# TensorE multiplies tiles of ones ahead of the stages of an eight-layer network

## The chip, the cores and the metric

The kernel runs on one core of a Trainium2 chip. The metric is the device time of one execution in microseconds (us). A core has TensorE for matrix products (PE; its weight loads are listed apart, as PEld), VectorE (DVE), ScalarE (ACT), GpSimd (POOL), and SyncE (SP), which here only issues DMAs. Each engine runs its own instruction list in order. Engines wait for one another on semaphores.

## The reference, cut to what matters

A stream `x` of 32 sequences of 128 tokens with 128 features goes through four pairs of an attention layer and a feed-forward layer, and each layer adds its result to the stream. The four attentions read a context of 128 tokens with 96 features per sequence. Their heads differ: 16 heads of 8 in the first and the third (the third masks queries by a padding mask), one head in the second, eight in the fourth.

The feed-forward layers are mixtures of experts. The first (GELU, 8 experts, one for each token) and the third (gated, 8 experts; its layer holds also a causal self attention of 16 heads, with rotary positions and a gate) and the fourth (plain products) send each token to experts that a router picks. The second has 15 experts and one shared one, and all experts are computed for every token. Every layer norms its input:

```
def _layernorm(x, axis=-1, eps=1e-05):
    m = jnp.mean(x, axis=axis, keepdims=True)
    v = jnp.var(x, axis=axis, keepdims=True)
    return (x - m) / jnp.sqrt(v + eps)
```

## The kernel before

The stream stays in SBUF as `X`, in 8 groups of 4 sequences (RING = 4). Nine stages follow one another, and each engine works through the list `phases`, so that its instructions of one stage all stand behind those of the stage ahead:

- a0, the first attention, with the routing of the first experts between its steps; then f0, the first experts, on 23 blocks of 256 tokens each
- a1, the second attention (one head); then f1, the 15 + 1 dense experts
- a2, the third attention, and b2, the causal self attention, with the routing of the third experts between its steps; then f2, those experts on 23 blocks
- a3, the fourth attention, with routing; then f3, the last experts, on blocks that are fixed ahead

a0, a2 and b2 are built by `attention16`, a1 by `attention1`, a3 by `attention8`, f1 by `experts`, and f0, f2 and f3 by `routed`. Each has a function `tensor(e)` that issues TensorE's part of the stage. It begins with `before(e)`, a wait for the end of the stage ahead (its last addition into `X`), then waits for weights (`sem(p + "weights")`) and constants (`consts_ready`).

An attention is a pipeline over the 32 sequences. In step i it works on several sequences at once, each at another place: the norm and its transpose (`pe_hT`, L404, and L1052 and L1264 in the other two builders) are the first, the projections (`pe_qkv`, L412, L415, L416) the next, then scores, softmax, values and output. In the first steps of a stage only the first places have work: this is the pipeline's fill. At the end of a stage the reverse holds.

In a stage of routed experts the rows of tokens, sorted by expert, lie in device memory as `hs`. POOL scatters them there at the end of the routing. SP waits for the semaphores `s_scat` of the scatters, and then loads the blocks `tok` (L2081). TensorE turns a block (`T_`, L2173), and multiplies by the weights (`z`, L2184 to L2186, and `y`, L2202). Ahead of the first block it sums the counts of tokens per expert (L2209), with a tile of ones in bf16, `ones_b`.

In f1 `prologue` turns the first group (`prep`, L1601) and computes its router's products (`logits`, L1609). `body` then runs over the experts: `z` (L1621 to L1623), `y` (L1642), and the router's weights, turned (`bias`, L1652).

In a3, POOL sets two arrays to zero ahead of the stage's first step (L1464 and L1465, semaphore `s_pad`), and TensorE waits for them. PSUM is one tensor `PS` of eight banks of 512 columns; bank 0 belongs to the scores or to the first product of each stage.

`ones_b` is set by VectorE near the end of its list of constants, and counted by `bf_ready`.

Of the kernel before, what the change touches and what calls it, by code (L numbers as in the profile page):

```python
# [22 lines left out]
B, T, D, C = 32, 128, 128, 96  # L23
RING = 4
GROUPS = B // RING
# [9 lines left out]
HR = 4  # L35
# [29 lines left out]
def unrolled(last):  # L65

    def tick(t):
        return lambda lag: Item((t - lag) // RING, (t - lag) % RING) if 0 <= t - lag < B else None
    for t in range(B + last):
        yield tick(t)  # L70


def build(nc, a, out):
    ctx = ExitStack()
    with ctx:
# [105 lines left out]
        zeroed, zeroed_last, bf_ready = sem("zeroed"), sem("zeroed_last"), sem("bf_ready")  # L181
        lgD, located = sb("lgD", [T, 2, RING, 16]), sb("located", [T, RING, 16])
        squares, ssq = sb("squares", [T, D]), sb("ssq", [T, 2, RING])
        N_BF = 3
        ones = sb("ones", [T, T])
        minus_ones = sb("minus_ones", [T, T], F32R)
        hT4 = sb("hT4", [D, 2, RING * T])
# [51 lines left out]
        S_ps, ST_ps = PS[:, 0:2, :], PS[:, 2:4, :]  # L239
        TP = [PS[:, 4, :], PS[:, 5, :]]  # L240
        FR, OB = PS[:, 6, :], PS[:, 7, :]

        x_dram = a["x"].rearrange("(g s) t d -> t g s d", s=RING)
        out_dram = out.rearrange("(g s) t d -> t g s d", s=RING)
# [64 lines left out]
        def attention16(p, before, kind, post=None):  # L309
            at = counted_from(dict(reached))  # L310
# [211 lines left out]
                m.then_inc(s_out, 1)  # L522

            def tensor(e):
                before(e)
                e.wait_ge(s_pad, at(s_pad, n_pad))
                e.wait_ge(sem(p + "weights"), 16 * n_loads[p[:2]])
                e.wait_ge(consts_ready, N_CONSTS)
                if post:
                    e.wait_ge(bf_ready, N_BF)  # L530
                if causal:
                    for item in unrolled(last):
                        if it := item(L):
                            pe_turn(e, it)
                        if it := item(L + 2):
                            pe_scoresT(e, it, 0)
                        if post:
                            pe_post_route(e, item)
                        if it := item(L + 3):
                            pe_values(e, it, 0)  # L540
                        if it := item(L + 1):
                            pe_stack_k(e, it)
                        if it := item(L):
                            pe_scores(e, it, 0)
                        if it := item(L + 1):
                            pe_stack_q(e, it)
                        if it := item(L + 3):
                            pe_values(e, it, 1)
                        if post:
                            pe_post_turn(e, item)  # L550
                        if it := item(F):
                            pe_hT(e, it)
                        if it := item(L):
                            pe_scores(e, it, 1)
                        if it := item(G):
                            pe_gate(e, it)
                        if it := item(L + 2):
                            pe_scoresT(e, it, 1)
                        if it := item(F):
                            pe_qkv(e, it)  # L560
                        if it := item(O):
                            pe_out(e, it)
                else:
                    for item in unrolled(last):
                        if it := item(L):
                            pe_turn(e, it)
                        if it := item(L + 1):
                            pe_stack_k(e, it)
                            pe_stack_q(e, it)
                        if post:  # L570
                            pe_post_route(e, item)
                        if it := item(L + 3):
                            pe_values(e, it, 0)
                        if it := item(L):
                            pe_scores(e, it, 0)
                        if post:
                            pe_post_turn(e, item)
                        if it := item(F):
                            pe_hT(e, it)
                        if it := item(L + 2):  # L580
                            pe_scoresT(e, it, 0)
                        if it := item(L + 3):
                            pe_values(e, it, 1)
                        if it := item(F):
                            pe_qkv(e, it)
                        if it := item(O):
                            pe_out(e, it)
                        if it := item(L):
                            pe_scores(e, it, 1)
                        if it := item(L + 2):  # L590
                            pe_scoresT(e, it, 1)
# [430 lines left out]
        def attention1(p, before, pre=None):  # L1022
# [24 lines left out]
            def tensor(e):  # L1047
# [30 lines left out]
                def pe_values(it):  # L1078
                    e.wait_ge(s_pT, at(s_pT, it.n + 1))
                    if due(it.n):  # L1080
                        e.wait_ge(s_done, at(s_done, it.n))
                    e.matmul(OB[:, 0:T], pT1[:, it.s, :], v1[:, it.s, :], start=True, stop=True).then_inc(s_av, 1)
                before(e)
                e.wait_ge(sem(p + "weights"), 16 * n_loads[p[:2]])
                e.wait_ge(consts_ready, N_CONSTS)
                for item in unrolled(5 + lead):
                    if it := item(5 + lead):
                        pe_values(it)
                    if it := item(2 + lead):
                        pe_qkv(it)  # L1090
                    if it := item(4 + lead):
                        pe_pT(it)
                    if it := item(3 + lead):
                        pe_scores(it)
                    if it := item(1 + lead):
                        pe_hT(it)
# [105 lines left out]
        def attention8(p, before, pre=None, post=None):  # L1202
# [36 lines left out]
            def tensor(e):  # L1239
# [101 lines left out]
                def pe_out(it):  # L1341
                    issued["out"] += 1
                    e.wait_ge(s_oT, at(s_oT, it.n + 1))
                    for t in range(4):
                        m = e.matmul(OB[:, 0:D], oT8[:, it.s % 2, t * T:(t + 1) * T], w[p + "wo"][:, t, :],  # L1345
                                     start=(t == 0), stop=(t == 3))
                    m.then_inc(s_out, 1)
                before(e)
                e.wait_ge(sem(p + "weights"), 16 * n_loads[p[:2]])
                e.wait_ge(consts_ready, N_CONSTS)  # L1350
                e.wait_ge(s_pad, at(s_pad, 2))
                if post:
                    e.wait_ge(bf_ready, N_BF)
                for item in unrolled(last):
# [189 lines left out]
        def experts(p, before, E, tiles, kind, top_k, source, shared=False):  # L1544
# [48 lines left out]
            def tensor(e):  # L1593
# [79 lines left out]
                    m.then_inc(s_loc, 1)  # L1673

                def prologue():
                    prep(0, 0)
                    logits(0, 0)
                    if kind == "linear":
                        positions(0)

                def body(g, b, more):
                    for x in range(n_exp + 1):
                        if x < n_exp:
                            for t in range(per_e):
                                z(g, b, x * per_e + t)
                        if x == TURN and more:
                            prep(g + 1, 1 - b)
                        if x == LOGITS and more:
                            logits(g + 1, 1 - b)
                        if kind == "linear" and x == ROUTE + 1 and more:  # L1690
                            positions(g + 1)
                        if x >= 1:
                            y(g, b, x - 1)
                        if b2 is not None and x == 1:
                            bias(g, b)
                    if b2 is not None:
                        bias_rows(g, b)
                groups(e, prologue, body)


# [295 lines left out]
        def routed(p, before, E, tiles, kind, source, rows, rows_zero, turn_place, route_place, fixed=False):  # L1996
# [169 lines left out]
            def tensor(e):  # L2166
# [40 lines left out]
                if not fixed:  # L2207
                    e.wait_ge(s_sel, at(s_sel, GROUPS))
                    e.matmul(CNT[:, 0:E], ones_b[:, :], selc[:, GROUPS % 2, RING, 0:E], start=True, stop=True)\  # L2209
                     .then_inc(s_cnt, 1)  # L2210
                for t in range(J + 2):
                    if t < J:
                        T_(t)
                    if NZ and 0 <= t - 1 < J:
                        z(t - 1)
                    if 0 <= t - 2 < J:
                        y(t - 2)


            n = [0]  # L2220
# [454 lines left out]

        @block.vector
        def _(e):
            e.memset(neg_half[:], -0.5).then_inc(consts_ready, 1)
            e.memset(vx[:], 0.0).then_inc(consts_ready, 1)
            e.memset(ones[:], 1.0).then_inc(consts_ready, 1)  # L2680
# [9 lines left out]
                e.tensor_copy(dst[:].rearrange("p (j t) -> p j t", j=4),  # L2690
                              causal_in[:, i, :].unsqueeze(1).broadcast_to([T, 4, T])).then_inc(consts_ready, 1)
            e.tensor_scalar(half_bgate[:], w["b2_bgate"][:], 0.5, None, ALU.mult).then_inc(consts_ready, 1)
            e.memset(ones_b[:], 1.0).then_inc(bf_ready, 1)
            e.tensor_copy(earlier_b[:], earlier[:]).then_inc(bf_ready, 1)
            e.tensor_copy(region[:], regions[:, 0, :]).then_inc(bf_ready, 1)
            for p in phases:
# [114 lines left out]
```

## Time and profile before

| | us |
|---|---|
| median of 3 runs | 1831.16 (1830.19 to 1835.32) |
| profiled execution, span from its first to its last instruction | 1828.9 |
| PE busy | 1480.1 (81%) |
| DVE busy | 1300.8 (71%) |
| ACT busy | 975.6 (53%) |
| POOL busy | 855.7 (47%) |

The profile gives its execution's span alone. What lies around it is not recorded, and the median of the runs is 2.26 us above it. Busy times overlap, as the engines run side by side. The granted clock is the share of full speed at which TensorE's clock ran: it has two levels here, 1.00 (2.4 GHz) and 0.50 (1.2 GHz).

### The profile page before, as it was taken

The page shows a single profiled execution, that of the slowest core. Times are in us where ns is not written, and L with a number is a line of the kernel's source. Part 1 is how long each engine was busy: PE and PEld are TensorE (multiplying, and loading weights), DVE is VectorE, ACT ScalarE, POOL GpSimd, SP SyncE. Part 2 cuts the span into 40 slices and gives each one's busy share as a digit, 9 for nine tenths or more (in the row PEclk, how much of TensorE's full clock was granted, in tenths as well). Part 3 has the DMA queues.
Part 4 walks back from the last instruction along what each step waited for, and adds up shares of the span by engine and source line. Part 5 has one row for each costly group of instructions (what it writes and reads, how often), then busy time and mean ns, then how long its engine had stood idle before and what let it go on. Part 6 is the DMA issues. An engine that isn't in the chain of part 4 may idle for free. (4 is left out here: it accounts for less than half of the span.)

```text
span 1828.9 us, 37607 instructions
## 1 busy us (share of the span) xinstructions
PE 1480.1 (81%) x11614; PEld 1149.2 (63%) x11614; DVE 1300.8 (71%) x4152; ACT 975.6 (53%) x2017; POOL 855.7 (47%) x1432
## 2 busy tenths in 40 slices
PE   5999948966998998888885888888666999999830
PEld 3666638955777777555553555555466898888630
DVE  4999952267877776688875888888555688887522
ACT  2888835556343333577772877788433444444310
POOL 2456653375100000233325777898545555665426
PEclk9999978989899999699995999999878899999975
DMA  6777126611000000000000000000075000000043
GB/s 209 239 259 249 42 68 207 184 49 37 1 2 1 1 1 1 7 9 9 9 3 1 1 2 1 6 9 7 23 208 174 14 14 14 20 21 18 25 141 89
DMA packets 60977, 108.56 MB, mean 59 GB/s; under 512 B 11716, under 2 KB 49749, under 8 KB 59989
## 3 DMA queue, kind: packets, MB, share of 16 engines
q1 hardware_dynamic: 54644, 93.67, 16.3%
q0 software_dynamic: 6144, 12.60, 2.3%
q8 instruction: 92, 1.51, 0.3%
q14 instruction: 97, 0.79, 0.1%
HBM read 89.72 MB, written 52.17 MB: 78 GB/s over the span
## 5 line engine op out<-in xcount | busy, mean ns | idle before, releaser
L717 DVE TENSOR_REDUCE parts<-PS 128x8 fp32r<-128x1024 f32 x192 | 234.2, 1220 | 42.8 <-PE PS L463 38.7
L955 ACT ACTIVATE P<-PS 128x1024 f32<-128x1024 f32 x192 | 198.3, 1033 | 67.3 <-PE PS L478 67.2
L932 ACT CAST qS<-PS 32x512 fp32r<-32x512 f32 x384 | 220.9, 575 | 8.3 <-PE PS L430 4.9
L1799 DVE SCALAR_TENSOR_TENSOR X<-PS,wt,X 128x128 f32 (+1 forms) x480 | 134.5, 344 | 46.2 <-PE PS L1642 39.9
L1931 ACT ACTIVATE P<-PS,w_f_b 128x512 f32<-128x512 f32 x128 | 88.0, 687 | 143.1 <-PE PS L1623 141.3
L279 POOL TENSOR_TENSOR ve<-mv,eps_t 128x1 f32<-128x1 f32 x160 | 31.7, 198 | 265.2 <-DVE mv L275 262.5
L1642 PEld LDWEIGHTS PS<-w_f_w,P 128*128 128x128 f32 x1024 | 129.6, 192 | 39.9 <-issue 28.0
L1642 PE MATMUL PS<-w_f_w,P 128*128 128x128 f32 x1024 | 141.5, 282 | 13.8 <-DVE X L1799 12.0
L430 PE MATMUL PS<-ident_r,parts 128*128 128x128 f32 x768 | 126.7, 293 | 30.2 <-issue 25.8
L478 PE MATMUL PS<-qS,kS 128*128 128x512 f32 x384 | 147.2, 438 | 1.0 <-ACT P L955 0.8
L430 PEld LDWEIGHTS PS<-ident_r,parts 128*128 128x128 f32 x768 | 105.8, 201 | 54.4 <-issue 43.2
L846 POOL TENSOR_TENSOR rrs<-rsq,neg_half 128x20 f32<-128x20 f32 x32 | 113.8, 3556 | 39.2 <-DVE rsq L647 39.0
L494 PE MATMUL PS<-P,vx 128*32 128x128 f32 x3072 | 127.1, 286 | 4.2 <-ACT P L955 4.2
L463 PE MATMUL PS<-kx,qT 32*128 32x512 f32 x384 | 101.1, 522 | 2.2 <-ACT qT L918 2.2
L494 PEld LDWEIGHTS PS<-P,vx 128*32 128x32 f32 x3072 | 74.7, 111 | 38.0 <-issue 26.2
L281 POOL TENSOR_TENSOR rstd<-ve,neg_half 128x1 f32<-128x1 f32 x160 | 89.7, 561 | 12.5
L827 POOL TENSOR_TENSOR parts<-qk,parts 128x128 fp32r<-128x128 f32 x192 | 83.9, 457 | 7.3 <-DVE parts L705 6.3
L1455 POOL TENSOR_TENSOR parts<-ident,mx 128x1024 fp32r<-128x1024 f32 x32 | 60.8, 1899 | 54.2 <-DVE mx L1394 54.2
L1854 POOL TENSOR_TENSOR ve<-mv,eps_t 128x4 f32<-128x4 f32 x8 | 1.6, 199 | 178.6 <-DVE mv L1710 178.6
L924 ACT CAST kS<-PS 128x512 fp32r<-128x512 f32 x96 | 56.8, 592 | 41.2 <-PE PS L430 41.2
L478 PEld LDWEIGHTS PS<-qS,kS 128*128 128x128 f32 x384 | 64.9, 196 | 21.4 <-ACT P L955 16.5
L1330 PE MATMUL PS<-P 128*128 128x128 f32 x512 | 70.0, 280 | 6.6 <-DVE lgD L2285 3.0
(303 smaller groups left out, 4283.7 us busy)
## 6 DMA issues: line engine op xcount, KB each, us to landing
P<-in_f_blob SPq DMA_DIRECT2D x12, 578.0 KB
Y<-in_f_blob SPq DMA_DIRECT2D x11, 578.0 KB
ctxT<-in_ctxT SPq DMA_DIRECT2D x128, 48.0 KB
tok<-hs SPq DMA_DIRECT2D x46, 128.0 KB, 3.1
hs<-yo SPq DMA_DIRECT2D x46, 128.0 KB, 4.0
P<-in_f_blob SPq DMA_DIRECT2D x12, 450.0 KB
Y<-in_f_blob SPq DMA_DIRECT2D x11, 450.0 KB
w_f_w<-in_f_w SPq DMA_DIRECT2D x2, 1024.0 KB, 5.6
```

The source lines that it names most:

```text
L281: q.tensor_tensor(rstd[:, it.s, :], ve[:, it.s, :], neg_half[:, 0:1], ALU.pow).then_inc(s_rs, 1)
L430: m = e.matmul(TP[which][:, g * T:(g + 1) * T], parts[:, it.s, which, 4 * g:4 * g + 4, :, :].rearrange("p h c d -> p (h c d)"), ident_r[:, ...
L463: m = e.matmul(S_ps[:, i, :], qT[r:r + 32, it.s, :], kx[r:r + 32, it.s % 2, :, :].rearrange("p j t -> p (j t)"), start=not causal, stop=True)
L478: m = e.matmul(ST_ps[:, i, :], kS[:, it.s % 2, g, :], qS[:, it.s % 2, g, :, :].rearrange("p j t -> p (j t)"), start=not causal, stop=True)
L494: m = e.matmul(OB[32 * g:32 * g + 32, pair * T:(pair + 1) * T], vx[:, it.s, 128 * j + 32 * g:128 * j + 32 * g + 32], P[:, it.s % 2, 4 * g ...
L717: e.tensor_reduce(parts[:, it.s, 0, 8 * half:8 * half + 8, 3, 0], S_ps[:, :, :].rearrange("p i (j t) -> p (i j) t", t=T), AXX, ALU.max)\
L846: e.tensor_tensor(rrs[:, :], rsq[:, :], neg_half[:, 0:n_heads], ALU.pow).then_inc(s_rs3, 1)
L932: m = e.copy(qS[r, it.s % 2, :, j, :], TP[0][r, :].rearrange("p (g t) -> p g t", g=4))
L955: e.activation(P[:, it.s % 2, 8 * half:8 * half + 8, :].rearrange("p h t -> p (h t)"), ST_ps[:, :, :].rearrange("p j n -> p (j n)"), ACT.E ...
L1642: m = e.matmul(YP[(n_steps * b + x) % 2][:, s * T:(s + 1) * T], lhs, w2[:, x, t * D:(t + 1) * D], start=(t == 0), stop=(t == tiles - 1))
L1799: m = e.scalar_tensor_tensor(out=X_s, in0=rows, scalar=wt[:, b, s, x:x + 1], in1=X_s, op0=ALU.mult, op1=ALU.add)
L1931: e.activation(gt[:, (x % 2) * tiles + t, :], ZP[i % 4][:, :], ACT.Gelu if kind == "gelu" else ACT.Relu, bias=b1[:, x, t:t + 1]).then_inc( ...
```

## The change

A helper `spin(e, bank, n)` issues n matrix products of `ones_b` with `ones_b`, repeated to 512 columns, into PSUM bank 0. Nothing reads the result: the next product of the stage overwrites it. `ones_b` is set by VectorE's first instruction instead of a late one, under a semaphore of its own.

- a0: 34 products before `before(e)`, as soon as the ones are there, and 8 behind the waits for weights and constants
- a2 and b2: 20 before `before(e)`, 8 behind the waits
- a1: 20 and 20
- a3: 20 before `before(e)`, 30 behind the wait for POOL's zeros
- f1: 10 ahead of the groups; in the prologue 8, then `prep`, 8, then `logits`, 10
- f0 and f2: behind the product of the counts TensorE waits for all scatters (`s_scat`), and then issues 18
- f3: none

```
@@ -181,7 +181,7 @@
-        N_BF = 3
+        N_BF = 2
@@ -240,6 +240,14 @@
+        ones_ready = sem("ones_ready")
+        def spin(e, bank, n):
+            for _ in range(n):
+                e.matmul(PS[:, bank, :], ones_b[:, :], ones_b[:, :].unsqueeze(1).broadcast_to([T, 4, T]),
+                         start=True, stop=True)
@@ -522,10 +530,16 @@
             def tensor(e):
+                if kind == "cross":
+                    e.wait_ge(ones_ready, 1)
+                    spin(e, 0, 34)
+                else:
+                    spin(e, 0, 20)
                 before(e)
                 e.wait_ge(s_pad, at(s_pad, n_pad))
                 e.wait_ge(sem(p + "weights"), 16 * n_loads[p[:2]])
                 e.wait_ge(consts_ready, N_CONSTS)
+                spin(e, 0, 8)
@@ -1080,9 +1094,11 @@
+                spin(e, 0, 20)
                 before(e)
                 e.wait_ge(sem(p + "weights"), 16 * n_loads[p[:2]])
                 e.wait_ge(consts_ready, N_CONSTS)
+                spin(e, 0, 20)
@@ -1345,10 +1361,12 @@
+                spin(e, 0, 20)
                 before(e)
                 e.wait_ge(sem(p + "weights"), 16 * n_loads[p[:2]])
                 e.wait_ge(consts_ready, N_CONSTS)
                 e.wait_ge(s_pad, at(s_pad, 2))
+                spin(e, 0, 30)
@@ -1673,8 +1691,11 @@
                 def prologue():
+                    spin(e, 0, 8)
                     prep(0, 0)
+                    spin(e, 0, 8)
                     logits(0, 0)
+                    spin(e, 0, 10)
@@ -1695,6 +1716,7 @@
+                spin(e, 0, 10)
                 groups(e, prologue, body)
@@ -2208,6 +2230,9 @@
+                    for b in range(HR):
+                        e.wait_ge(s_scat[b], at(s_scat[b], 16 * RING * GROUPS // HR))
+                    spin(e, 0, 18)
@@ -2675,6 +2700,7 @@
         def _(e):
+            e.memset(ones_b[:], 1.0).then_inc(ones_ready, 1)
             e.memset(neg_half[:], -0.5).then_inc(consts_ready, 1)
@@ -2690,7 +2716,6 @@
-            e.memset(ones_b[:], 1.0).then_inc(bf_ready, 1)
```

## Rows read from the trace of the kernel before

**Rows 1.** Spans and mean granted clocks by core.

```profile
core 0: 1828.9 us, clock 0.924
```

**Rows 2.** Windows: busy time and count of each engine, granted clock, DMA.

```profile
core 0: us, PE busy (x) PEld busy (x) DVE busy (x) ACT busy (x) POOL busy (x), PEclk, DMA share, GB/s
...
15.20:44.30 29.10, 22.75 (x80) 14.48 (x84) 16.33 (x33) 11.36 (x22) 7.12 (x18) 1.00 0.72 224
...
252.50:286.60 34.10, 9.03 (x46) 7.48 (x47) 10.97 (x54) 5.02 (x13) 17.21 (x20) 0.50 0.45 153
...
730.40:764.50 34.10, 28.10 (x111) 17.19 (x111) 19.48 (x45) 13.64 (x27) 7.61 (x21) 0.50 0.02 7
...
972.80:1003.40 30.60, 18.86 (x48) 10.29 (x48) 19.69 (x68) 9.94 (x26) 21.30 (x35) 0.50 0.00 1
```

**Rows 3.** Timeline of PE in a0: start, us, instruction, idle before and its releaser.

```profile
15.26 0.45 PE L404 MATMUL PS<-ident,h 128*128 128x128 f32 x1 [15.26 <-DVE h L288]
17.42 0.80 PE L415 MATMUL PS<-w_a_wq,hT 128*128 128x128 f32 x2 [1.72 <-ACT hT L942]
...
46.57 0.49 PE L415 MATMUL PS<-w_a_wq,hT 128*128 128x128 f32 x2 [0.22 <-ACT hT L942]
...
52.90 0.49 PE L415 MATMUL PS<-w_a_wq,hT 128*128 128x128 f32 x2 [0.38 <-ACT hT L942]
```

**Rows 4.** Timeline of PE in f1, 512-column products at full clock.

```profile
703.67 0.39 PE L1622 MATMUL PS<-kx,parts 128*128 128x512 f32 x1
703.90 0.39 PE L1623 MATMUL PS<-kS,parts 128*128 128x512 f32 x1
```

**Rows 5.** Timelines of SP's queue and of PE, start of f0 and f2.

```profile
275.82 5.85 SPq L2081 DMA_DIRECT2D tok<-hs  x6
280.92 1.12 PE L2173 MATMUL PS<-ident,tok 128*128 128x128 f32 x4 [18.71 <-DMA tok<-hs]
1335.82 5.83 SPq L2081 DMA_DIRECT2D tok<-hs  x6
1339.25 1.39 PE L2173 MATMUL PS<-ident,tok 128*128 128x128 f32 x4 [17.41 <-DMA tok<-hs]
```

**Rows 6.** Windows: the first work of a0, a1, f2 and a3.

```profile
15.20:22.40 7.20, 3.63 (x10) 1.81 (x10) 2.24 (x7) 1.81 (x3) 1.17 (x3) 1.00 1.07 297
...
372.90:378.40 5.50, 4.39 (x17) 3.52 (x17) 2.09 (x8) 1.44 (x6) 4.17 (x7) 0.50 0.16 37
...
1339.20:1344.70 5.50, 4.97 (x21) 4.17 (x22) 1.82 (x5) 3.33 (x6) 1.28 (x1) 0.50 0.33 96
...
1417.80:1425.20 7.40, 6.20 (x26) 5.54 (x26) 2.82 (x6) 2.01 (x4) 2.53 (x5) 0.50 0.07 18
```

**Rows 7.** Timeline of PE, end of f0 and start of a1.

```profile
359.61 3.74 PE L2202 MATMUL PS<-Y,vx 128*128 128x128 f32 x32
372.92 0.45 PE L1052 MATMUL PS<-ident,h 128*128 128x128 f32 x1 [9.58 <-DVE h L288]
```

**Rows 8.** Timeline of PE in f1, first turn of the router's weights.

```profile
467.04 0.60 PE L1652 MATMUL PS<-ident,wt 128*16 128x128 f32 x4 [1.97 <-DVE wt L1783]
```

**Rows 9.** Timeline of PE, ends and starts around a2 and b2.

```profile
725.54 1.12 PE L1660 MATMUL PS<-w_f_b,wT 16*128 16x128 f32 x8
731.03 0.45 PE L404 MATMUL PS<-ident,h 128*128 128x128 f32 x1 [4.37 <-DVE h L288]
967.01 0.48 PE L521 MATMUL PS<-ident,oT 128*128 128x128 f32 x1 [1.56 <-DVE oT L745]
972.84 0.45 PE L404 MATMUL PS<-ident,h 128*128 128x128 f32 x1 [5.35 <-DVE h L684]
```

**Rows 10.** Timelines of POOL and PE at the start of a3.

```profile
1412.80 1.10 POOL L1465 MEMSET P<- 128x1168 f32 x1
1417.80 0.45 PE L1264 MATMUL PS<-ident,h 128*128 128x128 f32 x1 [13.78 <-DVE h L288]
```

**Rows 11.** Windows: the last work of a0, ahead of the row at 252.50.

```profile
247.00:252.50 5.50, 3.42 (x49) 2.23 (x46) 2.76 (x13) 1.55 (x3) 3.75 (x10) 1.00 0.04 12
```

More of the change, by code:

```diff
@@ L183, in build @@
         squares, ssq = sb("squares", [T, D]), sb("ssq", [T, 2, RING])
-        N_BF = 3
+        N_BF = 2
         ones = sb("ones", [T, T])
@@ L241, in build, with spin @@
         FR, OB = PS[:, 6, :], PS[:, 7, :]
+        ones_ready = sem("ones_ready")
+        def spin(e, bank, n):
+            for _ in range(n):
+                e.matmul(PS[:, bank, :], ones_b[:, :], ones_b[:, :].unsqueeze(1).broadcast_to([T, 4, T]),
+                         start=True, stop=True)
         x_dram = a["x"].rearrange("(g s) t d -> t g s d", s=RING)
@@ L524, in tensor @@
             def tensor(e):
+                if kind == "cross":
+                    e.wait_ge(ones_ready, 1)
+                    spin(e, 0, 34)
+                else:
+                    spin(e, 0, 20)
                 before(e)
@@ L528, in tensor @@
                 e.wait_ge(consts_ready, N_CONSTS)
+                spin(e, 0, 8)
                 if post:
@@ L1082, in pe_values @@
                     e.matmul(OB[:, 0:T], pT1[:, it.s, :], v1[:, it.s, :], start=True, stop=True).then_inc(s_av, 1)
+                spin(e, 0, 20)
                 before(e)
@@ L1085, in tensor @@
                 e.wait_ge(consts_ready, N_CONSTS)
+                spin(e, 0, 20)
                 for item in unrolled(5 + lead):
@@ L1347, in pe_out @@
                     m.then_inc(s_out, 1)
+                spin(e, 0, 20)
                 before(e)
@@ L1351, in tensor @@
                 e.wait_ge(s_pad, at(s_pad, 2))
+                spin(e, 0, 30)
                 if post:
@@ L1675, in prologue @@
                 def prologue():
+                    spin(e, 0, 8)
                     prep(0, 0)
+                    spin(e, 0, 8)
                     logits(0, 0)
+                    spin(e, 0, 10)
                     if kind == "linear":
@@ L1697, in body @@
                         bias_rows(g, b)
+                spin(e, 0, 10)
                 groups(e, prologue, body)
@@ L2210, in tensor @@
                      .then_inc(s_cnt, 1)
+                    for b in range(HR):
+                        e.wait_ge(s_scat[b], at(s_scat[b], 16 * RING * GROUPS // HR))
+                    spin(e, 0, 18)
                 for t in range(J + 2):
@@ L2677, in _ @@
         def _(e):
+            e.memset(ones_b[:], 1.0).then_inc(ones_ready, 1)
             e.memset(neg_half[:], -0.5).then_inc(consts_ready, 1)
@@ L2692, in _ @@
             e.tensor_scalar(half_bgate[:], w["b2_bgate"][:], 0.5, None, ALU.mult).then_inc(consts_ready, 1)
-            e.memset(ones_b[:], 1.0).then_inc(bf_ready, 1)
             e.tensor_copy(earlier_b[:], earlier[:]).then_inc(bf_ready, 1)
```

## Prediction, on record before the changed kernel was run

> **What bounds the kernel now.** I read the core's line first. One core, a span of 1828.9 us, mean granted clock 0.924 [rows 1]. Full speed is 1.00, the other level 0.50, so TensorE's clock was at half for about (1 - 0.924) / 0.5 x 1828.9 = 278 us. PE is busy 81% of the span, more than any other engine, so what it does slowly may cost time.
>
> Next come the windows, to see where those 278 us lie and how full PE is there [rows 2]. They lie at the ends and the beginnings of stages. From 252.50 to 286.60 (the end of f0's routing) PE works 9.03 of 34.10 us: the clock is low because there is nothing to do, POOL and the DMAs set the time, and a faster PE gains little. f2 repeats this at 1310. From 730.40 to 764.50 (a2's fill) PE works 28.10 of 34.10 us and the clock stays at half: there PE sets the pace. b2's fill, from 972.80, has 18.86 of 30.60, and POOL 21.30. a0's fill shows 1.00 in its window [rows 2], but only because the view has no record of the clock ahead of 44.3. The timeline corrects that: the pair of projections at L415 takes 0.80 us at 17.42 and 0.49 us at 46.57 [rows 3]. So a0's fill too ran at half. A full clock saves 1 - 0.49/0.80 = 0.39 of PE's busy time.
>
> **What the change adds and what each part costs.** It adds no DMA and removes no work; the moved memset stands first on VectorE, whose first result TensorE wants only at 15.26 [rows 3], so it costs nothing. What it adds is PE time, and what it may bring is the full clock in the work behind it. Three prices are needed.
>
> (1) One product of ones: 128 x 512 products at full clock start 0.23 us apart, 703.67 to 703.90 [rows 4]. Double at half clock, 0.46. (The rows' operands are f32, the ones bf16; no row shows bf16 at this size. I take them as equal; if not, every burst below scales.)
>
> (2) The delay until the clock rises after PE starts. At f0's first block dense work starts at 280.92 and the half-clock stretch ends at 286.6; at f2's, 1339.25 and 1344.7 [rows 2, 5, 6]: 5.7 and 5.5 us. These starts have small gaps between transposes; the ones have none. I take 4 us, with 2 and 5.7 as ends. So n products that begin at half clock last 0.23 n + 0.5 x 4 = 0.23 n + 2.0 us (ends: 0.23 n + 1.0 and + 2.85).
>
> (3) What comes back: 0.39 of the PE busy time in the first work of the stage, where the clock then lasts.
>
> By stages:
>
> - **a0.** 42 products, 42 x 0.23 + 2.0 = 11.7 us, done ahead of the norm at 15.26 as VectorE starts at once [rows 3]; hidden. The first step has 3.63 us of PE work up to 22.40 [rows 6], 0.39 of it is 1.4. Other engines and the loads (DMA share 1.07) share that step, so -0.8; ends -1.4 and 0.
> - **f0.** The scatters have landed when SP issues the token loads, 275.82 [rows 5]. 18 products from there: 4.1 + 2.0 = 6.1, until 281.96, where the first turn began at 280.92: +1.0. The dense work until the clock rose had 4.97 us in f2's like window [rows 6], x 0.39 = 1.9 back. Net -0.9; ends -1.9 and 0.
> - **a1.** f0's last product ends at 363.35 at full clock [rows 7]. 40 x 0.23 = 9.2, until 372.55; the first turn came at 372.92. Hidden, with 0.37 to spare. PE works 4.39 of the next 5.50 us at half [rows 6]: 1.7 back, a little more later. POOL's gathers, 4.17 of the 5.50, may hold it. -2.0; ends -3.0 and 0.
> - **f1.** 36 products, among the steps of norm and router. They push the first expert's products back by some 2 us, but PE stands 1.97 us ahead of 467.04 for the router's weights, which come through VectorE [rows 8]. Hidden as long as the router's own products aren't late. -0.4 for a better clock; ends -1.5 and +2.0 (the cover gone).
> - **a2.** f1's last product ends at 726.66; 28 x 0.23 = 6.4, until 733.1; the first turn came at 731.03 [rows 9]. +2.1, all of it on the path: the norm of that sequence was ready. The first step, like a0's, gives 1.4 back. +0.7; ends 0 and +2.1.
> - **b2.** a2's last product ends at 967.49, at half clock as I take it (0.50 in the window right behind [rows 2]). 28 products last 6.4 + 2.0 = 8.4, until 975.9, against 972.84 [rows 9]: +3.1. The first step here is one turn of 0.45 and a pair of projections of about 1.2 (L415's 0.80 for 128 columns, 192 here): 1.65 x 0.39 = 0.6 back. +2.5; ends +1.4 and +4.0.
> - **f2.** Scatters landed at 1335.82; 6.1 us, until 1341.9, against 1339.25 [rows 5]: +2.7, and 1.9 back as in f0. +0.8; ends -0.3 and +1.7.
> - **a3.** The 20 ahead of the wait run in the idle 13.78 us and cost nothing; then PE stands again until POOL's memset ends at 1413.90 [rows 10], and the clock is low again, as in the rows. 30 products, 6.9 + 2.0 = 8.9, until 1422.8, where the first turn began at 1417.80 [rows 10]: +5.0. The first step has 6.20 us of PE work [rows 6], 2.4 back, and I allow 0.7 (a third of that) in the step behind it. +1.9; ends +0.9 and +2.8.
>
> Sum: -0.8 - 0.9 - 2.0 - 0.4 + 0.7 + 2.5 + 0.8 + 1.9 = +1.8 us. On the profiled span that is 1830.7. The median of the runs stands 2.26 above the span, which I leave: 1831.2 + 1.8 = 1833.0. All low ends at once give -5.8, all high ones about +13; as they are independent, the forecast's own range is 1828 to 1839.
>
> **Why the clock shouldn't last through the fills.** Ahead of the fall at 252.50, PE was busy 3.42 of 5.50 us, 62% [rows 11]. a0's fill has 22.75 us of PE work at half clock in 29.10 [rows 2]. At full clock that is 22.75 x 0.61 = 13.9, and with the others' time hardly shorter (25 us or so, by the full-clock step below) some 55%. That is no more than what was there before the fall. The change has no product within the steps that would fill them.
>
> **The rivals.**
>
> *The clock lasts.* The three fills of `attention16` hold what the bursts begin. For it: the steady steps that follow run at full clock, and they too have gaps. Against: rows 11. a0: four steps from 17.42 to 46.57 take 29.15 us, at full clock one takes 52.90 - 46.57 = 6.33 [rows 3], so 3.8 less, and 1.4 in the first: -5.2. a2's fill has as many steps: -5.0, with the burst's +2.1, -2.9. b2 is held by POOL (21.30): -1.3 and +3.1, +1.8. a1 at its end, -3.0; a3 +0.8; f0, f1 and f2 as above. Sum -5.2 - 0.9 - 3.0 - 0.4 - 2.9 + 1.8 + 0.8 + 0.8 = -9.0: 1822. Were PE the only bound, 0.39 of 22.75, 28.10 and 18.86, it would be lower still, about 1810.
> By the Trainium skill (TensorE: Matmul & The Clock Gate, Terms) the penalty is about the throttled time times 1 - K/N; with 278 us that gives, as an estimate, 139 us to win. The trace disagrees: 9.03 of 34.10 in the row at 252.50 is work, the rest is waiting.
>
> *The bursts only hold PE (the other side).* The clock rises, then falls again before the first steps gain, since they wait for ACT and DVE at every turn, or the time gained is eaten by those engines. Then each burst that ends behind the old first turn costs all it holds: f0 +1.0, f1 +1.0, a2 +2.1, b2 +3.1, f2 +2.7, a3 +5.0, +14.9: 1846. From about 40% of this the kernel is slower beyond the measurement. For it: b2's first step is mostly waiting. Against: f0's and f2's first blocks and a3's first step are dense, 4.97 of 5.50 and 6.20 of 7.40 [rows 6].
> The Trainium skill (same page, HAM oscillation) says that a wait between pieces of work brings the half clock back each time; a3's gap between its two bursts is such a place.
>
> *The ones don't raise the clock.* Then each product costs 0.46: f0 and f2 18 x 0.46 = 8.3, +3.2 and +4.9; b2 12.9, +7.5; a3 13.8, +9.9; a1 and a2, which begin at full clock, about +4 and +5; a0 about +4, no longer hidden; about +40: 1871. For it: nothing but that no row shows ones. Against: any dense products raised it at 286.6.
>
> **The chances.** About 0.3%, 5.5 us, is what a measurement of this kernel can tell from no change. The forecast 0.63, of it 0.04 faster, 0.52 same, 0.07 slower. The clock lasts: 0.20, all faster. Held only: 0.13, slower. No rise: 0.04, slower. So faster 0.24, same 0.52, slower 0.24. The range 1819 to 1843 leaves out the low part of the first rival (0.05), most of the second (0.09) and the third (0.04).
>
> **What the profile of the changed kernel would show.** Right: full clock from the first turn of f0, f2, a2, a3 on and half clock again within a0's, a2's and b2's fills, L415 going from 0.49 to 0.80 after a step or two; first turns some 2 us later in a2, 3 in b2, 5 in a3 after the same release; a1's first turn not later. The clock lasts: L415 at 0.49 from the first step, mean clock above 0.96. Held only: 0.80 in the first steps behind the bursts. What would make it wrong: a product of ones shorter or longer than 0.23; a rise far from 4 us; a first turn that had other cover than I saw.

## The result, and the profile after

Over 20 runs of each kernel on the same chips, the median went from 1834.45 to 1838.76 us. The ratio is 1.0028, with a 95% interval of 1.0017 to 1.0040: slower by 4.3 us between the medians, and by 3.1 to 7.3 by the interval. One run of the changed kernel, 1889.71 us at a mean clock of 0.805, was in a slow state and is left out of the ratio. The kernel before had 1831.16 over the first three runs; over twenty it stands 3.3 higher.

In the changed kernel's trace L248 is the product of ones, L412 the transpose of the norm in a0, a2 and b2 (L404 before), L423 the projection (L415), L1066 and L1280 the transposes of a1 and a3, L1619 f1's, and L2195 the turn of a block (L2173). Its span and clock, as in [rows 1]:

```profile
core 0: 1837.0 us, clock 0.933
```

The span is 8.1 us longer than that of the profile before, though the mean clock rose from 0.924. So more clock did not mean less time. The windows, with the columns of [rows 2]:

```profile
15.10:20.10 5.00, 1.66 (x7) 0.84 (x7) 1.49 (x5) 1.68 (x3) 1.17 (x3) 1.00 1.07 268
20.20:40.60 20.40, 17.54 (x54) 10.81 (x54) 13.13 (x25) 7.93 (x18) 5.96 (x15) 0.50 0.72 233
...
733.60:760.80 27.20, 24.13 (x102) 15.23 (x100) 16.60 (x35) 13.12 (x25) 6.76 (x18) 0.50 0.03 6
...
976.00:979.20 3.20, 0.92 (x3) 0.43 (x3) 2.04 (x10) 0.37 (x1) 1.79 (x1) 1.00 0.00 0
979.40:1003.10 23.70, 15.54 (x40) 8.65 (x41) 16.08 (x51) 9.06 (x24) 17.11 (x28) 0.50 0.01 1
...
1412.80:1416.20 3.40, 0.00 (x0) 0.00 (x0) 0.97 (x4) 0.00 (x0) 3.40 (x2) 1.00 0.13 39
```

Read the clock column. a0's first step runs at full clock, with PE busy 1.66 of 5.00 us; then the clock is at half until 40.6. a2's fill is at half from 733.6, b2's from 979.4, after a stretch with PE busy 0.92 of 3.20. The bursts raise the clock, and in these three fills it lasts for about one step. The last row lies between a3's two bursts: PE does nothing, and the clock still stands at 1.00; it fell at 1416.2, before the burst of 30 began. Now the timeline of PE, with the bursts and the first turns behind them, to be set against [rows 3, 5, 7, 9, 10]:

```profile
1.05 10.19 PE L248 MATMUL PS<-ones_b 128*128 128x512 bf16 x34 [1.05 <-DVE ones_b L2703]
12.86 1.89 PE L248 MATMUL PS<-ones_b 128*128 128x512 bf16 x8 [1.62 <-DVE half_bgate L2718]
15.11 0.30 PE L412 MATMUL PS<-ident,h 128*128 128x128 f32 x1 [0.36 <-DVE h L296]
17.12 0.49 PE L423 MATMUL PS<-w_a_wq,hT 128*128 128x128 f32 x2 [1.72 <-ACT hT L956]
21.83 0.80 PE L423 MATMUL PS<-w_a_wq,hT 128*128 128x128 f32 x2 [0.35 <-ACT hT L956]
...
274.51 6.53 PE L248 MATMUL PS<-ones_b 128*128 128x512 bf16 x18 [13.63 <-DMA hs<-hD,idx]
280.88 0.60 PE L2195 MATMUL PS<-ident,tok 128*128 128x128 f32 x4
...
361.15 8.80 PE L248 MATMUL PS<-ones_b 128*128 128x512 bf16 x40
370.80 0.33 PE L1066 MATMUL PS<-ident,h 128*128 128x128 f32 x1 [0.85 <-DVE h L296]
...
723.22 6.22 PE L248 MATMUL PS<-ones_b 128*128 128x512 bf16 x28
729.27 0.27 PE L412 MATMUL PS<-ident,h 128*128 128x128 f32 x1
...
965.92 7.76 PE L248 MATMUL PS<-ones_b 128*128 128x512 bf16 x28
973.52 0.27 PE L412 MATMUL PS<-ident,h 128*128 128x128 f32 x1
...
1338.04 5.54 PE L248 MATMUL PS<-ones_b 128*128 128x512 bf16 x18 [14.73 <-DMA hs<-hD,idx]
1343.42 0.60 PE L2195 MATMUL PS<-ident,tok 128*128 128x128 f32 x4
...
1408.21 4.48 PE L248 MATMUL PS<-ones_b 128*128 128x512 bf16 x20
1418.40 8.91 PE L248 MATMUL PS<-ones_b 128*128 128x512 bf16 x30 [5.71 <-POOL P L1483]
1427.14 0.27 PE L1280 MATMUL PS<-ident,h 128*128 128x128 f32 x1
```

The sign to look for is the bracket of the first turn. In a0 and a1 it is there (0.36 and 0.85 us of idle time, ended by VectorE's `h`): PE was waiting for data, the burst was hidden. In f0, a2, b2, f2 and a3 it is gone: the data lay ready, and PE was still busy with ones.

Both traces hold the same 11614 other products, in the same order on PE, so each can be paired with its twin. The table gives by how much the difference (after minus before) grows in each part of a stage: from the last product of the stage ahead to the first turn, over the fill (in f0 and f2 the first block, in f1 the first 20 us), and over the rest. The first column is what the prediction gave for gap and fill together.

| | forecast | gap ahead | fill | rest |
|---|---|---|---|---|
| a0 | -0.8 | -0.15 | -1.96 | +0.78 |
| f0 | -0.9 | +1.29 | -1.99 | 0.00 |
| a1 | -2.0 | -0.09 | -2.41 | +0.24 |
| f1 | -0.4 | -0.08 | -0.92 | +1.92 |
| a2 | +0.7 | +1.61 | -1.25 | +1.64 |
| b2 | +2.5 | +2.05 | -0.48 | +1.27 |
| f2 | +0.8 | +2.70 | -1.66 | +1.85 |
| a3 | +1.9 | +4.98 | -2.18 | +0.36 |
| f3 | 0 | +0.03 | | +0.55 |
| sum | +1.8 | +12.3 | -12.9 | +8.6 |

The gaps cost 12.3 us and the fills gave back 12.9. The 8.6 us of the last column lie where no edit is near. Whether they belong to the change is a matter for experiments.

### The profile page after: what moved, and what is told of

Its sections match the earlier page's. It is cut to its first block and busy times, and to the rows that moved or that the text cites. A ratio compares the mean times of both kernels' runs of the same rounds, so it can differ in the third digit from the quotient of the medians.

```text
span 1837.0 us, 38129 instructions
## 1 busy us (share of the span) xinstructions
PE 1534.0 (84%) x11874; PEld 1165.3 (63%) x11874; DVE 1301.9 (71%) x4152; ACT 975.2 (53%) x2017; POOL 856.1 (47%) x1432
## 5 line engine op out<-in xcount | busy, mean ns | idle before, releaser
L1821 DVE SCALAR_TENSOR_TENSOR X<-PS,wt,X 128x128 f32 (+1 forms) x480 | 134.6, 345 | 47.0 <-PE PS L1660 40.6
L1660 PE MATMUL PS<-w_f_w,P 128*128 128x128 f32 x1024 | 141.7, 283 | 13.9 <-DVE X L1821 12.0
L860 POOL TENSOR_TENSOR rrs<-rsq,neg_half 128x20 f32<-128x20 f32 x32 | 113.8, 3556 | 40.6 <-DVE rsq L661 40.5
L248 PE MATMUL PS<-ones_b 128*128 128x512 bf16 x260 | 68.6, 427 | 36.7 <-DMA hs<-hD,idx 28.4
```

The source lines that it names most:

```text
L860: e.tensor_tensor(rrs[:, :], rsq[:, :], neg_half[:, 0:n_heads], ALU.pow).then_inc(s_rs3, 1)
L1660: m = e.matmul(YP[(n_steps * b + x) % 2][:, s * T:(s + 1) * T], lhs, w2[:, x, t * D:(t + 1) * D], start=(t == 0), stop=(t == tiles - 1))
L1821: m = e.scalar_tensor_tensor(out=X_s, in0=rows, scalar=wt[:, b, s, x:x + 1], in1=X_s, op0=ALU.mult, op1=ALU.add)
```

## The experiments

Theory A is the prediction's forecast: a burst costs what it ends behind the old first turn, and returns what the first steps gain. Rival B puts the extra time into the last column. Rival C says that the gains are given back, as other engines hold the fills.

**1. No bursts where they hold PE.** The products in f0, a2, b2, f2 and a3 are left out.

```
                 if kind == "cross":
                     e.wait_ge(ones_ready, 1)
                     spin(e, 0, 34)
-                else:
-                    spin(e, 0, 20)
...
-                spin(e, 0, 8)
+                if kind == "cross":
+                    spin(e, 0, 8)
...
-                    for b in range(HR):
-                        e.wait_ge(s_scat[b], at(s_scat[b], 16 * RING * GROUPS // HR))
-                    spin(e, 0, 18)
```

> Leaves out the products of ones in f0, a2, b2, f2 and a3; those in a0, a1 and f1 stay. Theory A (a burst costs what it ends behind the stage's old first turn, and returns what the first steps gain): in the trace the gaps ahead of the first turns of f0, a2, b2, f2 and a3 go back to those of before (18.7, 4.4, 5.4, 17.4, 13.8 us), and their fills lose the gain; against the changed kernel +0.9 in f0, -0.4 in a2, -1.5 in b2, -1.0 in f2, -2.8 in a3, together about -5 us, ratio to before about 0.9995. Rival B (the extra time lies in the ends of a0, a2 and b2 and in the middle of f1, where the clock fell in the profiled execution and no edit is near): nothing of it depends on these bursts, the ratio stays about 1.003.

Measured: ratio 0.9994 (0.9982 to 1.0006), 0.34% below the changed kernel, or 6.2 us. B as it stood, a ratio that stays at 1.003, falls: most of what the change loses hangs on these bursts. In the trace the gaps ahead of the five first turns are back at 17.8, 4.4, 5.4, 16.9 and 13.6 us. Yet one place that B named changed with them: f1's middle, 1.9 us longer in the changed kernel's profile, is as before again. What the bursts that stay, in a0, a1 and f1, bring is within the noise of the runs (-3.3 to +1.1 us). One of them has a price that A had not counted; the start of f1 here, then in the changed kernel:

```profile
449.88 5.71 PE L248 MATMUL PS<-ones_b 128*128 128x512 bf16 x18
455.42 0.60 PE L1616 MATMUL PS<-ident,h 128*128 128x128 f32 x4
```

```profile
448.56 4.05 PE L248 MATMUL PS<-ones_b 128*128 128x512 bf16 x18
452.60 1.10 PE L1619 MATMUL PS<-ident,h 128*128 128x128 f32 x4
```

Here the clock was at half when the 18 began; they took 5.71 us instead of 4.05, and f1's first turn came 1.4 us later behind a1's end.

**2. The bursts in idle time.** The same stages get bursts, but sized to end before the old first turn, and none waits for what the stage's work waits for.

```
                 else:
-                    spin(e, 0, 20)
+                    spin(e, 0, 11 if causal else 18)
...
-                spin(e, 0, 8)
+                if kind == "cross":
+                    spin(e, 0, 8)
...
-                spin(e, 0, 20)
+                spin(e, 0, 58)
                 before(e)
...
-                spin(e, 0, 30)
...
-                    for b in range(HR):
-                        e.wait_ge(s_scat[b], at(s_scat[b], 16 * RING * GROUPS // HR))
-                    spin(e, 0, 18)
+                    spin(e, 0, 70 if kind == "gelu" else 64)
```

> Every burst is sized and placed to end ahead of the old first turn: a2 18 and b2 11 before the wait for the stage ahead and none behind it, a3 58 before the wait and none behind the zeros, f0 70 and f2 64 right behind the counts, without the wait for the scatters; a0, a1 and f1 as in the change. Theory A: gaps as before, gains as in the change or more: a0 -2, f0 -2, a1 -2, f1 -1, a2 -1, f2 -2, a3 -2 to -3: about -12 us, ratio about 0.9935. Rival B: the gaps are no matter, the ratio stays about 1.003. Rival C (the gains of the first steps are given back later in the stage): no faster than before, ratio about 1.000.

Measured: 0.9968 (0.9955 to 0.9981), 5.9 us faster than before and 11.0 us (0.60%) faster than the changed kernel. PE at b2, f2 and a3:

```profile
964.57 3.80 PE L248 MATMUL PS<-ones_b 128*128 128x512 bf16 x11
970.13 0.30 PE L412 MATMUL PS<-ident,h 128*128 128x128 f32 x1 [1.76 <-DVE h L699]
...
1318.85 15.57 PE L248 MATMUL PS<-ones_b 128*128 128x512 bf16 x64
1336.34 0.44 PE L2195 MATMUL PS<-ident,tok 128*128 128x128 f32 x2 [1.93 <-DMA tok<-hs]
...
1400.51 12.68 PE L248 MATMUL PS<-ones_b 128*128 128x512 bf16 x58
1414.36 0.30 PE L1281 MATMUL PS<-ident,h 128*128 128x128 f32 x1 [1.17 <-DVE h L296]
```

The bracket is back at each first turn, those of f0 and a2 included (1.76 and 0.38 us): PE waits for data again, though the bursts of these five stages have 221 products together where the change has 142. The gap sum of the table, 12.3, is about what was won. The gain over before is half of the 12 us expected. In this profile the fills behind a0 give back 7.4 us where A had 10 to 11, nothing of it in b2. C's part "no faster" falls.

**3. Longer bursts.** b2 36 behind the waits, f2 36, a3 60.

```
-                spin(e, 0, 8)
+                spin(e, 0, 36 if causal else 8)
...
-                spin(e, 0, 30)
+                spin(e, 0, 60)
...
-                    spin(e, 0, 18)
+                    spin(e, 0, 18 if kind == "gelu" else 36)
```

> The change with longer bursts in three stages: b2 36 in place of 8 behind the waits, f2 36 in place of 18, a3 60 in place of 30. Theory A: 28, 18 and 30 products more at full clock, 0.216 us each as in the changed kernel's f1 burst or a0's second: +6.0, +3.9 and +6.5, all on the path: +16 us against the changed kernel, ratio to before about 1.012. Rival B and any in which the bursts lie beside other work: within 3 us of the changed kernel.

Measured: 1.0129 (1.0108 to 1.0149), 1.0% or 18.5 us above the changed kernel. The bursts and first turns:

```profile
969.40 13.74 PE L248 MATMUL PS<-ones_b 128*128 128x512 bf16 x56
982.98 0.27 PE L412 MATMUL PS<-ident,h 128*128 128x128 f32 x1
...
1351.59 9.45 PE L248 MATMUL PS<-ones_b 128*128 128x512 bf16 x36 [14.67 <-DMA hs<-hD,idx]
1360.88 0.38 PE L2195 MATMUL PS<-ident,tok 128*128 128x128 f32 x2
...
1435.67 15.25 PE L248 MATMUL PS<-ones_b 128*128 128x512 bf16 x60 [6.58 <-POOL P L1483]
1450.75 0.27 PE L1280 MATMUL PS<-ident,h 128*128 128x128 f32 x1
```

28 more products take 5.98 us more in b2, 18 take 3.91 in f2, 30 take 6.34 in a3: 0.21 to 0.22 us each. Each one behind the release is paid in full: the gaps ahead of these three stages are 17 us longer than in the change, and the runs say 18.5.

**4. The kernel before once more.** No edit.

> The kernel before once more, to see by stage how two of its executions differ. Theory A: the gaps ahead of the stages and the fills come out as in the first profile within 0.3 us each; the ends of a0, a2 and b2 and the middle of f1 may each be 1 to 2 us longer or shorter by when the clock falls. Rival B: these ends too come out as in the first profile, so that their change belongs to the edit.

This execution's span was 1837.4 us, 8.5 longer than the first profile of the same kernel, and as long as that of the changed kernel. The gaps agree within 0.3 us in all stages but f0 (17.64 against 18.71, the landing of a transfer). The rest does not. PE in a0, with [rows 3]:

```profile
47.75 0.80 PE L415 MATMUL PS<-w_a_wq,hT 128*128 128x128 f32 x2
57.14 0.49 PE L415 MATMUL PS<-w_a_wq,hT 128*128 128x128 f32 x2
```

Here a0 still ran at half clock at 47.75, where in the first profile it was at full at 46.57; that made 4.2 us. Some 3.5 us more came in f2's blocks, behind a late transfer and a fall of the clock, and 1.8 at a2's end. A's expectation holds for a2's end. It missed as to where most of the difference lies: in the moment at which the clock comes back in a fill, which it had taken as fixed, and in f2.

**5. The fills held.** To experiment 2, products within the first four steps of a0 and a2 are added, into bank 7, which these steps leave free.

```
-                    for item in unrolled(last):
+                    for t, item in enumerate(unrolled(last)):
                         if it := item(L):
                             pe_turn(e, it)
+                            if t <= 4:
+                                spin(e, 7, 4)
...
                             pe_hT(e, it)
+                            if t <= 4:
+                                spin(e, 7, 7 if t == 1 else 5)
...
                             pe_qkv(e, it)
+                            if t == 1:
+                                spin(e, 7, 3)
```

> The bursts in idle time of the second experiment, and products of ones within the first four steps of a0 and a2 as well (into PSUM bank 7, which these steps leave free): 4 behind each turn of queries and keys, 5 behind each transpose of the norm (7 in the first step, and 3 behind its projections). Theory A (the bursts' gain ends where the clock falls, one step into a fill that leaves TensorE idle; kept busy, it stays at full clock): full clock from 15 us on through a0's fill and from the first turn through a2's, the steps there 1 us or more shorter each, 3 to 6 us less in a0 and 2 to 3 in a2 than the second experiment, ratio about 0.9925. Rival C (the fills are held by VectorE and ScalarE, so that the clock gives nothing back there, and the products only stand in the way): 0.997 or slower.

Measured: 0.9904 (0.9888 to 0.9920): 17.6 us faster than before, 11.7 faster than experiment 2, more than A's 0.9925. It is the fastest kernel of this study. a0's and a2's fills, in windows with the columns of [rows 2]:

```profile
18.00:42.00 24.00, 21.24 (x136) 12.21 (x134) 17.36 (x36) 11.65 (x24) 6.01 (x16) 1.00 0.83 259
722.70:748.20 25.50, 22.41 (x138) 12.91 (x142) 17.41 (x38) 11.41 (x24) 5.43 (x14) 1.00 0.03 9
```

Both stand at 1.00 throughout. From the first transpose of the norm to the eighth, a0 takes 44.5 us (15.47 to 59.92) where the first profile of before has 48.9, the second 53.2 and experiment 2's 52.2, and a2 44.4 (722.65 to 767.03) where they have 50.1, 50.1 and 48.8. C falls: with the clock kept, the fills do get shorter.

**6. b2's fill held too.** 8 products behind each transpose and 10 behind each projection in its first steps.

```
                             pe_hT(e, it)
+                            if t <= 6:
+                                spin(e, 7, 8)
...
                             pe_qkv(e, it)
+                            if t <= 6:
+                                spin(e, 7, 10)
```

> The kernel above, and in b2's first steps 8 products behind each transpose and 10 behind each projection too. Theory A, with POOL's share (21.3 of 30.6 us in b2's fill of the kernel before): the clock holds there, but the fill gets shorter by 1 us at most, or longer by as much where a product stands in the way: ratio within 0.001 of the kernel above. Were TensorE the bound there: some 5 us less.

Measured: 0.9921 (0.9907 to 0.9935), no gain over experiment 5. b2's fill:

```profile
955.90:989.60 33.70, 30.13 (x128) 15.16 (x128) 20.30 (x69) 11.29 (x29) 23.37 (x35) 0.91 0.00 1
```

The clock was at 0.91 instead of 0.50, and the time from b2's first transpose to its fourth was 23.5 us (955.86 to 979.35) against 23.7 before (972.84 to 996.51) and 23.1 in experiment 5. So in these first three steps PE does not set the pace. POOL is the busiest engine there without the products (17.31 of 23.67 us before); that it sets the pace was not tested. The next three steps are another matter. Here are those first three before, and then the next three before, in experiment 5 and here:

```profile
972.84:996.51 23.67, 13.07 (x34) 6.81 (x34) 14.02 (x50) 5.86 (x16) 17.31 (x25) 0.50 0.00 1
996.51:1023.42 26.91, 23.08 (x148) 13.93 (x149) 20.63 (x63) 20.25 (x41) 19.55 (x31) 0.87 0.00 1
982.87:1013.00 30.13, 27.22 (x148) 16.70 (x149) 20.35 (x63) 20.49 (x41) 19.81 (x31) 0.71 0.01 1
979.35:1009.60 30.25, 28.94 (x186) 16.75 (x185) 20.81 (x63) 20.28 (x41) 21.58 (x31) 0.95 0.00 1
```

In experiment 5 the clock was lower there than before, PE was busy for 27.22 of 30.13 us, and these steps took 3.2 us longer than before. With the products the clock was at 0.95, but PE was busy for 28.94 of 30.25 us, which left the stage's own work little room, and nothing was won. Whether fewer products would gain here was not tried.

**7. Only a0 held.** The kernel before with a0's two bursts and its first steps held as in experiment 5, and nothing else.

> The kernel before with a0's part alone: its two bursts, and its first four steps held as in the fifth experiment. No other products of ones. Theory A: a0's fill at full clock from the first step, the steps from the first turn to the point where the clock came back 5 us or more shorter than before: ratio about 0.997, and the runs lie closer together than those of before (8.7 us between the lowest and the highest), as the moment of the clock's return in a0's fill is what moves most between executions. Rival C: ratio 1.000 and the same spread.

Measured: 0.9960 (0.9941 to 0.9978), 7.3 us faster than before, from one stage. The runs still spread over 10.4 us, 1824.58 to 1835.01, though a0 is held. Those of before spread over 8.7 in the first twenty, and over 17.2 in the seventeen taken along with this experiment. So the runs do not lie within the 8.7 us that A named, and the moment of a0's return is not what spreads them most.

**8. The change once more.** No edit.

> The changed kernel once more, by stage. Theory A: the gaps ahead of f0, a2, b2, f2 and a3 again about 1.3, 1.6, 2.0, 2.7 and 5.0 us longer than those of before, within 0.7 us each; the rest of the difference to the first profile lies where the clock came back at another time in a0's fill and in the ends of stages.

Span 1843.5 us, 6.5 longer than in the first profile of the change. Three of its bursts:

```profile
969.55 8.93 PE L248 MATMUL PS<-ones_b 128*128 128x512 bf16 x28
...
1344.70 6.91 PE L248 MATMUL PS<-ones_b 128*128 128x512 bf16 x18 [15.39 <-DMA hs<-hD,idx]
...
1426.23 8.00 PE L248 MATMUL PS<-ones_b 128*128 128x512 bf16 x30 [5.71 <-POOL P L1483]
```

The gaps against before were 1.2, 1.6, 3.2, 4.7 and 4.1 us (f0, a2, b2, f2, a3), 14.8 in all. Those of b2, f2 and a3 miss the 0.7 us that was allowed: the same burst, begun at half clock, is up to 1.4 us longer or 0.9 shorter, by when the clock rises in it. The largest other difference between the two profiles of the change is in a0's fill, 5.6 us, as A had said: L423 takes 0.49 us again at 44.46 in the first, and still 0.80 at 46.51 and 56.00 in the second.

## Why the prediction was right, and where it missed

The forecast was 1833.0 and no clear change, +1.8 us; measured was 1838.76, in the range of 1819 to 1843, but at +4.3 us, and the interval (from +3.1) leaves out +1.8. That a burst costs what it ends behind the old first turn is shown; several sizes and one cover were off, and that the total came out as near as it did is in part luck.

*The gaps.* The prediction had +1.0, +2.1, +3.1, +2.7 and +5.0 in f0, a2, b2, f2 and a3, 13.9. The two profiles of the change show 12.6 (against the profile before, f0 to a3 in the table) and 14.8. Experiments 1 to 3 show that this is time on the path: taken away, doubled, or moved into idle time, it does what it should. For a3, 30 products were to take 8.9 us; they took 8.91 and 8.00.

*The prices.* A product of ones took 0.21 to 0.22 us where 0.23 was taken from f32 rows. The burst's extra time at half clock, taken as 2.0 us (1.0 to 2.85), was 1.5 to 3.0 in f0, b2, f2 and a3 over both profiles: the burst's time less 0.216 a product.

The Trainium skill (TensorE: Matmul & The Clock Gate, Part 1: The HAM clock gate) says that the monitor runs by itself and isn't started by the kernel, so that the same kernel warms up at another moment in another run. The trace agrees: the kernel before had a0's projections back at 0.49 us at 46.57 in one execution and only at 57.14 in the other.

*How long the clock lasts.* The rival that it lasts through the fills did not come true: L423 takes 0.49 us at 17.12 and 0.80 at 21.83. The falls came where the prediction had put them, in a0's, a2's and b2's fills (PE was busy 0.92 of 3.20 us ahead of the one in b2), and with products added in these steps experiment 5 kept the clock in a0 and a2. The prices of 5.2 us for a0's fill and 5.0 for a2's were close to what experiment 5 gave against the first profile of before (4.5 and 5.7); against the second it was 8.7 in a0.

*What came back.* 12.1 us was forecast over all fills; the table shows 12.9. That they agree is partly luck, as a0's fill in it hangs on when the clock came back: over the four pairs of the two profiles of before and the two of the change it is between 6.2 us shorter and 3.6 longer. a0's first step alone gave 1.0 (0.8 was forecast). The other fills gave 10.7 to 12.6 in the four pairs, where 11.3 was forecast. a3's share was too large: 3.1 us was forecast, 2.2 and 1.0 came against the first profile of before. In the second step of the table's profile the clock fell again: the products at L1287 take 1.16 us at 1427.85 and 2.08 at 1433.38.

*f1, a cover that was misplaced.* "Hidden as long as the router's own products aren't late" put the cover at 467.04, where PE waits for the router's weights. The burst of 18 ahead of `prep` has its cover elsewhere, in the 4 us until VectorE's `h`. In both profiles of the change it just fits: 4.05 us, and f1's first turn is no later than before. It no longer fits when the clock is at half as it begins: +1.4 us in experiment 1, +1.1 in experiment 5. A burst that was to give 0.4 us then gives nothing.

*What the sum left out.* Two executions of one kernel differ by 8 us in their spans, by when the clock returns in a0's fill, by f2's blocks, and by the ends of stages. The profiled execution of before was the sixth shortest of its twenty runs, so the +8.6 of the table's last column can't be given to the change as a whole: the kernel before moves by 8.5 us against itself in experiment 4, 4.3 of them in such places. One part of it has a place. f1's middle is 1.8 to 3.3 us longer in the two profiles of the change and in experiment 3, which keeps all its bursts, and within 0.3 us of before in the other six, though four of these have the same bursts in f1. The gaps cost 12.3 to 16.0 us over the four pairs. Less the fills behind a0 and a0's first step, and with f1's middle, that makes +2.5 to +5.7, and the +4.3 of the runs lies within. Why the clock falls in f1's middle under the change stays open. That stages shifted in time meet the falls of the clock less luckily is possible, and was not shown.

## What to carry to other kernels

Filler that raises TensorE's clock is free only as long as PE still waits for data at its end: look for the idle bracket at the first instruction behind it, and if it is gone, shorten the burst or start it earlier, before the wait and not behind it. A raised clock is worth something only where the following work keeps it, PE sets the pace, and the products that keep it leave PE room for the work (in b2 they did not): here products within the sparse first steps gave more (11.7 us) than those ahead of the stages (5.9 us, and a loss of 4.3 as the change placed them). When a gain of a few microseconds is argued from one execution, profile the old kernel twice first.

## What the runs showed of the hardware that was not expected

The moment at which the clock came back in a0's fill differed by some 10 us between executions of one kernel (full at 46.57, still half at 47.75 and back by 57.14), and cost 4.2 us. And the clock could fall to half for a few microseconds in the midst of a dense stage. PE in f1, before, in the changed kernel, and in experiment 6:

```profile
570.10 0.92 PE L1601 MATMUL PS<-ident,h 128*128 128x128 f32 x4 [1.59 <-DVE h L1724]
572.11 0.39 PE L1622 MATMUL PS<-kx,parts 128*128 128x512 f32 x1
...
565.05 0.92 PE L1619 MATMUL PS<-ident,h 128*128 128x128 f32 x4 [1.77 <-DVE h L1746]
567.74 0.63 PE L1640 MATMUL PS<-kx,parts 128*128 128x512 f32 x1
...
559.49 0.91 PE L1629 MATMUL PS<-ident,h 128*128 128x128 f32 x4 [1.87 <-DVE h L1756]
561.50 0.39 PE L1650 MATMUL PS<-kx,parts 128*128 128x512 f32 x1
```

In the changed kernel the products behind a wait of 1.77 us for VectorE went from 0.39 to 0.63 us, until 569.93, and the stretch cost 1.8 us. But the length of the wait does not tell it: the wait is in all ten profiles, 1.56 to 1.87 us long, and behind it the clock fell in three, the two of the change and experiment 3's. Behind the longest, experiment 6's, it did not.
